# One gathered tile in 64 is fetched row by row from the sync engine's queue

**Profiler page.** One profiled execution on the slowest core, in us unless ns is written; L12 is line 12 of the kernel. 1 busy time (PEld: TensorE's weight loads), 2 busy tenths in 40 slices (PEclk: granted clock), 3 DMA queues, 4 the chain that ended last, 5 costly groups with the idle time before them and its releaser, 6 DMA issues.

```text
span 1113.5 us, 18489 instructions
## 1 busy us (share of the span) xinstructions
PE 915.4 (82%) x5351; PEld 665.8 (60%) x5352; DVE 618.3 (56%) x1595; ACT 629.9 (57%) x1162; POOL 801.5 (72%) x841
## 2 busy tenths in 40 slices
PE   6399978987988797989798798989889788887962
PEld 6267756665666565666475566656656566655742
DVE  3356545555555655654556555555565564564564
ACT  5267754664665564755466466466566466565631
POOL 2577777777777777777777777777777777777770
PEclk9599987988988997989799898798899889889885
DMA  8544443443443533535335344353353353444220
GB/s 275 168 150 149 150 162 110 129 156 111 149 138 107 166 121 109 176 109 166 109 110 176 109 146 139 111 164 121 109 175 110 111 176 114 131 150 145 55 62 15
DMA packets 69384, 148.63 MB, mean 133 GB/s; under 512 B 16439, under 2 KB 44278, under 8 KB 62614
## 3 DMA queue, kind: packets, MB, share of 16 engines
q1 hardware_dynamic: 39946, 89.19, 22.6%
q0 software_dynamic: 26624, 54.58, 18.6%
q10 hardware_dynamic: 2700, 3.53, 0.9%
HBM read 140.83 MB, written 6.40 MB: 132 GB/s over the span
## 4 chain that ended last, share of the span: by engine, by line
POOL 37%; PE 33%; issue 19%; DVE 6%; DVEq 3%; DMA 3%; SPq 0%; POOLq 0%; ACT 0%; ACTq 0%
POOL gathered L429 37%; PE psE L666 8%; PE psM L672 7%; PE front L650 7%; PE front L661 5%; PE front L657 2%; DVEq L317 1%; DVE pre L865 1%; DMA gathered<-node_table,src_e 1%; PE front L621 1%; DMA spans_dram<-span_i 1%; PE front L622 1%; DMA src_rows<-in_src 1%; PE front L564 1%; DVEq L344 1%
## 5 line engine op out<-in xcount | busy, mean ns | idle before, releaser
L429 POOL DMA_INDIRECT gathered<-node_table,src_e x832 | 795.4, 956 | 283.6 <-issue 249.0
L672 PEld LDWEIGHTS psM<-wn,efw 128*128 128x128 f32 x1664 | 238.1, 208 | 153.8 <-issue 94.1
L865 DVE TENSOR_TENSOR pre<-psM,gathered 128x512 f32<-128x512 f32 x208 | 143.0, 688 | 259.5 <-issue 228.4
L650 PE MATMUL front<-onehot,h 128*128 128x64 f32 x1664 | 234.3, 289 | 55.3 <-DVE onehot L784 55.3
L498 ACT ACTIVATE tw<-ew,bt_c,wt_c 128x512 f32<-128x512 f32 x208 | 276.4, 1329 | 0.0
L672 PE MATMUL psM<-wn,efw 128*128 128x128 f32 x1664 | 241.5, 292 | 31.5 <-DVE pre L865 31.5
L650 PEld LDWEIGHTS front<-onehot,h 128*128 128x128 f32 x1664 | 226.5, 211 | 59.3 <-issue 59.3
L666 PE MATMUL psE<-h,we 128*128 128x512 f32 x416 | 261.6, 714 | 0.0
L507 ACT ACTIVATE h<-pre 128x512 f32<-128x512 f32 x208 | 131.8, 634 | 158.3 <-DVE pre L865 157.9
L474 ACT ACTIVATE eaT<-front 128x256 f32<-128x256 f32 x208 | 79.0, 380 | 250.4 <-PE front L661 223.1
L849 DVE SCALAR_TENSOR_TENSOR efw<-psE,be_c,tw 128x512 f32<-128x512 f32 x208 | 155.2, 746 | 105.1 <-PE psE L666 104.8
(11 more groups left out here) (83 smaller groups left out, 331.5 us busy)
## 6 DMA issues: line engine op xcount, KB each, us to landing
ew<-in_edge_weight SPq DMA_DIRECT2D x52, 1024.0 KB
ea<-in_edge_attr SPq DMA_DIRECT2D x52, 512.0 KB
gathered<-node_table,src_e POOLq DMA_INDIRECT x832
x_sb<-in_x SPq DMA_DIRECT2D x6, 512.0 KB, 9.6
out_y<-x_sb ACTq DMA_DIRECT2D x12, 256.0 KB
node_table<-h SPq DMA_DIRECT2D x4, 256.0 KB, 4.9
node_table<-tw SPq DMA_DIRECT2D x4, 256.0 KB, 3.8
node_table<-pre SPq DMA_DIRECT2D x2, 256.0 KB
```

The lines of the kernel that those rows point to most:

```text
L429: pool.indirect_dma_start(gathered[:, g % BODY, t * C:(t + 1) * C], None, table, bass.IndirectOffsetOnAxis(src_e[:, g, t:t + 1], 0)).then_ ...
L650: mm = nc.tensor.matmul(front_sums(k), h[:, (k - SUM_LAG) % BODY, t * C:(t + 1) * C], onehot[:, (k - SUM_LAG) % RING, t, :], start=(t == 0 ...
L672: mm = nc.tensor.matmul(psM[k % 2][:, at], efw[:, (k - MSG_LAG) % RING, at], wn1[:, 1, :], start=True, stop=True)
L865: nc.vector.tensor_tensor(tiled(pre[:, (k - MSG_LAG) % 2, :]), tiled(psM[k % 2][:, :]), tiled(gathered[:, place, :]), ALU.add).then_inc(pr ...
```

**Starting point.**

| | before |
|---|---|
| time, median of 3 | 1114.97 us |
| the profiled execution: time, span | 1115.32 us, 1113.5 us |
| TensorE matmul busy | 915.4 us (82%) |
| VectorE busy | 618.3 us (56%) |
| ScalarE busy | 629.9 us (57%) |
| GpSimd busy | 801.5 us (72%) |
| gathers by GpSimd | 832, 0.956 us each, from 37.3 us to 1084.9 us |
| GpSimd's waits for `pre` | 4.3 us in all |
| chain of waits | GpSimd 37%, TensorE 33%, issue 19%, VectorE 6%, DMA 3% |
| mean granted TensorE clock | 0.874 of full speed |
| DMA traffic over the span | 133 GB/s |

**Task.**

```python
ef = relu(edge_attr @ We1 + be1) @ We2 + be2          # 64 -> 128 -> 128 channels
ef = ef * sigmoid(edge_weight[:, None] @ Wt + bt)
msg = relu(concat([x[src], ef]) @ Wn1 + bn1) @ Wn2 + bn2
out = segment_sum(msg, dst, 6250) + x
y = layernorm(x + out)
```

**Change tried.** In 13 groups (9, 25, 41, ..., 201) GpSimd gathers three tiles. SP reads the 128 row numbers of the fourth from SBUF into registers, eight at a time, and issues one transfer of one row (512 bytes) for each into a buffer `fetched`. Half of the first tile's rows are issued ahead of SP's loop; then 32 rows are issued in each super, 16 after the load of the edges and 16 after the load of the weights, 128 in four supers. When all have landed and the place in the ring is free, one transfer copies `fetched` into `gathered`. VectorE waits for the counts that belong to such a group.

```diff
+    FETCHED = range(BODY + 1, G, 2 * BODY)
...
+        fetched = sb("fetched", [P, C])
...
+            def fetch_rows(g, part, of):
+                rows = src_rows[g % P:g % P + 1, g // P, :].rearrange("a (p j) -> a p j", j=TILES)
+                for n in range(part * P // of, (part + 1) * P // of, BATCH):
+                    _, picked = nc.values_load_multi_w_load_instructions(
+                        rows[:, n:n + BATCH, ORDER[TILES - 1]], engines=(SP_ENGINE,), min_val=0, max_val=N - 1)
+                    for p, row in enumerate(picked):
+                        sp.dma_start(fetched[n + p:n + p + 1, :], table[bass.ds(row, 1), :]).then_inc(fetched_in, 16)
+
+            def hand_over(g):
+                sp.wait_ge(fetched_in, 16 * P * (FETCHED.index(g) + 1))
+                wait(sp, pre_ready, g - (BODY - 1))
+                sp.dma_start(gathered[:, g % BODY, (TILES - 1) * C:TILES * C], fetched[:, :]).then_inc(tile_in, 16)
+
+            wait_table(sp)
+            for part in range(4):
+                fetch_rows(FETCHED[0], part, 8)
             for m in range(2, SUPERS):
+                g, chunk = FETCHED[m // SG], (m % SG) * 2
                 sp.wait_ge(front_ps, (m - 1) * SG)
                 load_edges(m % 2, (m - 1) * SE)
+                if chunk == 0:
+                    wait(sp, tile_in, 16 * (m // SG))
+                fetch_rows(g, chunk, 8)
                 sp.wait_ge(tw_ready, (m - 1) * SG)
                 load_weights_of(m % 2, (m - 1) * SE)
+                fetch_rows(g, chunk + 1, 8)
+                if chunk == 6:
+                    hand_over(g)
...
-                for t in range(TILES):
+                for t in range(TILES - 1 if g in FETCHED else TILES):
...
-                    dve.wait_ge(gather_in[place], (i if k < MSG_LAG else i + 1) * (16 * TILES))
+                    wait_rows(i, k, place, i if k < MSG_LAG else i + 1)
```

More of the change, by code:

```diff
@@ L42 @@
 PE_ENGINE = mybir.EngineType.PE
+SP_ENGINE = mybir.EngineType.SP
 ACT_ENGINE = mybir.EngineType.Activation
@@ L56 @@
 XCH = 2
+BATCH = 8
 RING = 4
@@ L181, in gnn_kernel @@
         gather_in = [sem(f"gather_in{i}") for i in range(BODY)]
+        fetched_in, tile_in, gather_few = (sem(n) for n in ("fetched_in", "tile_in", "gather_few"))
         y_out = sem("y_out")
@@ L248, in wait_table, with tile_fetched @@
                 eng.wait_ge(table_out[r], 16 * n)
+        def tile_fetched(i, k):
+            return (k - MSG_LAG) % BODY == FETCHED[0] % BODY and not (isinstance(i, int) and i * BODY + k - MSG_LAG < FETCHED[0])
         def live(i, k, lag):
@@ L426, in gather_group @@
             def gather_group(g):
-                for t in range(TILES):
+                for t in range(TILES - 1 if g in FETCHED else TILES):
                     pool.indirect_dma_start(
                         gathered[:, g % BODY, t * C:(t + 1) * C], None, table,
-                        bass.IndirectOffsetOnAxis(src_e[:, g, t:t + 1], 0)).then_inc(gather_in[g % BODY], 16)
+                        bass.IndirectOffsetOnAxis(src_e[:, g, t:t + 1], 0)).then_inc(gather_few if g in FETCHED else gather_in[g % BODY], 16)
             pool.wait_ge(src_e_ready, 2)
@@ L823, in more_windows, with wait_rows @@
                                 dve.wait_ge(more_added, n)
+            fetches, others = dve.alloc_register("dve_fetches"), dve.alloc_register("dve_others")
+            def wait_rows(i, k, place, uses):
+                if not tile_fetched(i, k):
+                    dve.wait_ge(gather_in[place], uses * (16 * TILES))
+                    return
+                if isinstance(i, int):
+                    n, other = (i + 1) // 2, i // 2 + 1
+                else:
+                    dve.reg_alu(fetches, i + 1, 1, ALU.logical_shift_right)
+                    n = dve.snap(fetches, min_val=1, max_val=len(FETCHED))
+                    dve.reg_alu(others, i + 2, 1, ALU.logical_shift_right)
+                    other = dve.snap(others, min_val=1, max_val=len(FETCHED) + 1)
+                wait(dve, gather_in[place], other * (16 * TILES))
+                dve.wait_ge(gather_few, n * (16 * TILES - 16))
+                dve.wait_ge(tile_in, n * 16)
             ahead = {}
```

**Estimate beforehand.** The prediction took GpSimd's gathers to bound the kernel: 13 fewer at 1.25 us save 16.3 us, less about 2 us for waits on TensorE, with SP's row transfers just fitting. It forecast 1101 us, range 1096 to 1150.

**After the run.** Run time went up by 53.0%.

| | before | after |
|---|---|---|
| time, median (8 runs each) | 1114.9 us | 1706.94 us |
| ratio, 95% interval | | 1.5305 (1.5289 to 1.5322) |
| span of the profiled execution | 1113.5 us | 1705.1 us |
| gathers by GpSimd | 832 | 819 |
| GpSimd waiting for `pre` | 4.3 us | 601.7 us |

The change made the kernel 53% slower. The forecast was 1101 us, in a range of 1096 to 1150.

What follows compares the result with a forecast made beforehand.

Steps and rivals of the forecast that it cites:

- GpSimd bounds the kernel, and 13 gathers of 1.25 us are worth 16.3 us: GpSimd starts a gather every 1.25 us and sets the pace; removing 13 of 832 saves 16.3 us, all on the path.
- TensorE can follow, with about 2 us taken back: TensorE can follow a 1.6% denser stream; about 2 us is lost where it is behind and GpSimd waits for a place.
- SP has 0.62 us for a row: SP must issue 128 row transfers per 16 groups, in about 80 us, thus 0.62 us for each.
- A row costs SP 0.45 to 0.55 us: Transfer issue, load share, register work and bound on SP: 58 to 70 us per tile, 64 to 76 with other work.
- The 64 rows ahead of the loop hold back the first edges, and the gathers' lead absorbs that: Rows issued before SP's loop delay the third set of edges by about 30 us, which the gathers' early lead should absorb.
- The strongest way to the other side: SP's rows at 0.65 us or more take 1082 us, tiles, edges and weights come late, about 1180 us; chance of slower 0.32.
- VectorE's added waits cost tenths of a microsecond: The waits added on VectorE cost only tenths of a microsecond, since that engine is idle.

**Why the prediction was wrong.**

The kernel became 53% slower because SP, which had spent 947 of 1113.5 us waiting for its turn to load edges and weights, needs 0.93 us of its own instruction time for every row, 128 x 0.93 = 119 us for a tile, while the gathers of 16 groups, the time in which it has to deliver a tile, last 80 us. SP issues the edge loads in the same order of program, so one round of them, with its 32 rows, took 30.5 us where GpSimd's 16 gathers need 20, and the engines waited: TensorE 698.8 us for edges, VectorE 161.4 us for the fetched tiles, and GpSimd 601.7 us behind them. That it is SP's instruction time is shown from both sides: with the same 1664 transfers at row numbers fixed in the program (0.30 us a row) the kernel took 1101.2 us; with the numbers loaded and bounded but not used (0.81 us a row) 1495.0 us; with six tiles fetched instead of thirteen, row by row as in the change, 1107.0 us against 1115.1 before.

Point by point:

- *GpSimd bounds the kernel, and 13 gathers of 1.25 us are worth 16.3 us.* Right. With these gathers left out and one plain transfer of 128 fixed rows in place of each, the kernel took 1098.8 us against 1115.1, 16.3 us less (13.8 to 18.0).
- *TensorE can follow, with about 2 us taken back.* TensorE follows; the 2 us are within the interval, neither shown nor excluded. GpSimd's waits for a free place grew by only 2 us (4.3 to 6.1 us) in that run.
- *SP has 0.62 us for a row.* Right, and right as the point on which everything hangs. It is what SP has before its other work: in the changed kernel loads and hand-over (the copy of the fetched tile into its place) took 124.6 - 119 = 5.6 us of a round, the 6 us that the forecast had added for them, and they leave (80 - 5.6) / 128 = 0.58 us for a row.
- *A row costs SP 0.45 to 0.55 us.* This is the step that failed; the trace has 0.93 us. Three terms were too small. The load of the numbers was taken as one load of 0.30 us shared by eight rows, 0.04 us a row; it is paid by the number, 1.91 us for eight, 0.24 us a row. The bound and its register work were read rightly (0.147 + 0.018 us, against 0.20 assumed), but with the gaps between them they take about 0.28 us a row. And the transfer is not the 0.24 us of its record: with two small register instructions (0.037 and 0.029 us) and the gaps it comes every 0.39 to 0.41 us. 0.24 + 0.28 + 0.40 makes 0.92. The largest miss is the load, 0.20 us; without it a row would cost 0.73 us and SP would still be too slow. What the gaps are is not shown. At the assumed price the rest of the forecast holds: with one number loaded for eight rows a row cost 0.45 us, all 1664 transfers were made, and the kernel took 1096.1 us.
- *The 64 rows ahead of the loop hold back the first edges, and the gathers' lead absorbs that.* With one number loaded for eight rows, the 64 rows still kept SP until 71.7 us, and the edges that were loaded at 51.5 us before were loaded then; TensorE did 287 matmuls from 60 to 120 us instead of 366, and the kernel still took only 1096.1 us. The step holds for a delay of 20 us. In the changed kernel they came at 101.8 us, a delay of 50 us. The forecast's 30 us was not run.
- *The strongest way to the other side: 0.65 us a row or more, 1180 us.* The way was the right one; the cost was nearly half as much again, and each 0.1 us a row is worth 13 x 128 x 0.1 = 166 us once SP is the bound. The price given was too low as well: by that slope, 0.65 us a row makes an estimated 1707 - 1664 x 0.28 = 1241 us. The forecast took 1082 us for the rows; the loads and hand-overs (13 x 5.6 = 73 us), the 42 us before the first row and the 47 us after the last hand-over come on top.
- *VectorE's added waits cost tenths of a microsecond.* Nothing speaks against it: they are in the kernel with the 13 gathers left out, which gained 16.3 us.

The Trainium skill, "Runtime: NRT & Kernel Launch", section "Instruction fetch mechanics", puts a load into registers at about 200 ns for each register, even in bulk; it says so of the runtime's loads from device memory. The loads here come from SBUF, and the runs agree: 0.20 us for each number beyond the first. An estimate by that page's figure is 8 x 0.2 = 1.6 us for a batch of eight, 0.2 us a row. In place of the 0.04 us that the forecast assumed, it takes the sum of the forecast's terms from 0.48 (0.24 + 0.04 + 0.20) to 0.64 us a row, past the budget of 0.62 us.

**What to carry to other kernels.**

An idle engine has a budget, not free time: count every instruction that it will execute for one unit of work, with the gap behind each, and compare the sum with the period of the unit. Past it the loss grows with the whole excess times the number of units. Another order of SP's work would not have been enough here: the rows alone are 13 x 119 = 1547 us of SP's time (an estimate), more than the whole kernel took before, and VectorE needs the tiles made of them. What it would have saved is not shown, as no run moved the edge loads. With the same code for 6 tiles instead of 13 the kernel gains 8 us, so the dose, not the idea, was at fault.

**What the runs showed of the hardware.**

- A load of numbers from SBUF into SP's registers took 0.52 us for one and 1.91 us for eight (medians of 208 each), 0.20 us on average for each further number. Other sizes were not measured. On VectorE one number took 0.31 us.
- A one-row transfer of 512 bytes with its address fixed in the program costs SP 0.30 us; with a row number of its own in a register it comes every 0.39 to 0.41 us, although its own record is no longer (0.228 us against 0.252 us). With one number for eight transfers, whose address is worked out once, it comes every 0.33 us.
- 1664 such transfers did not hold up what shares the queue: with fixed rows, and with one number for eight rows, the kernel kept its pace (1101.2 and 1096.1 us), and GpSimd's gathers kept 0.944 us each (median).
